# One program for all four phases of a decoder layer: the first phase joined to the second

### What is the reference?

```python
def attn(x):                                  # phase a
    q, k, v = elu(x @ Wq.T) + 1, elu(x @ Wk.T) + 1, x @ Wv.T     # 16 heads of 32
    kv_state, k_state = einsum(k, v), k.sum(tokens)
    attn_out = (q @ kv_state) / maximum(q @ k_state, 1e-6)
    local = 3-tap convolution of x over the tokens + conv_b
    return (attn_out + local) @ Wp.T + bp

def xattn(x, mem):                            # phase b; 4 heads of 128, one key/value head
    xn, mn = rmsnorm(x) * (1 + rms_scale), rmsnorm(mem) * (1 + rms_scale)
    q, k = rope(xn @ q_w) * HEAD_DIM ** -0.5, rope(mn @ k_w)
    probs = softmax(where(mem_mask, q @ k.T, MASK_FILL))
    return (probs @ (mn @ v_w)) @ out_w

x = x + attn(layernorm(x))
x = x + xattn(layernorm(x), ctx_1024)
x = x + ffn(layernorm(x))                     # phases c and d: recurrence, then output
```

### What was edited?

Phase a becomes five functions, one per engine, that run in the same block as the others; its scope, its barrier and the whole block `load_weights("bw", ...)` go away. Phase b's weights, first memory item and first x item are loaded, split and normalised in phase a's last two steps. The last item's output products, residual additions and store move from phase a's last step to step 0 of phase b; the output weight of phase b is loaded after that store and split in step 1. In each of phase a's steps with an old and a new item, the last of the four turns of x comes after the first of the four output products. Tiles and PSUM banks are placed anew, and some semaphores are merged, with the same waits.

```diff
+            bp = sb("bp", [P, D])
+            self.place = Place(nc, self.base + 1024 * 168)
+            res = sb("res", [P, T, D])
+            k = sb("k", [P, T, D])
...
-                    if old:
+                    if new and new.b == B - 1:
+                        sp.wait_ge(xT_ps.sem, xT_ps.upto(B - 1))
+                        self.b_load_mem(sp, 0)
+                        self.b_load_scale(sp)
+                        sp.wait_ge(stored.sem, stored.upto(0))
+                        sp.wait_ge(v_ps.sem, v_ps.upto(B - 1))
+                        self.b_load_x(sp, 0)
+                        sp.wait_ge(z_f.sem, z_f.upto(B - 2))
+                        self.b_load_query_weight(sp)
+                        sp.wait_ge(kq_ps.sem, kq_ps.upto(B - 1))
+                        self.b_load_memory_weight(sp)
+                        sp.wait_ge(kv_ps.sem, kv_ps.upto(B - 1))
+                        self.b_load_tables(sp)
+                    if new and old:
                         sp.wait_ge(x1_sb.sem, x1_sb.upto(old.b))
                         sp.dma_start(self.token_rows(self.x1, old.b), res[:, :, :]).then_inc(stored.sem, stored.unit)
                 pipeline(B, step)
-                sp.wait_ge(stored.sem, stored.upto(B - 1))
-
+
+            def store_last(sp):
+                sp.wait_ge(x1_sb.sem, x1_sb.upto(B - 1))
+                sp.dma_start(self.token_rows(self.x1, B - 1), res[:, :, :]).then_inc(stored.sem, stored.unit)
+            self.a_store_last = store_last
...
                         self.norm_power(pool, N, new.b + 1)
+                    if new is None:
+                        self.b_x_power(pool, 0)
                     if old:
                         for c in range(C):
...
+                    if new and new.b == B - 1:
+                        self.b_mem_power(pool, 0)
...
+                    if new is None:
+                        for c in range(C):
+                            self.b_memory_weight_high(act, c)
+                        for c in range(C):
+                            self.b_memory_high(act, c)
...
+                    if new and new.b == B - 1:
+                        for c in range(C):
+                            self.b_query_weight_high(act, c)
...
+                    if new is None:
+                        self.b_memory_low(dve, 0)
                     if old:
                         dve.wait_ge(rden_hi.sem, rden_hi.upto(old.b))
                         dve.tensor_tensor(rden_s[LOW:LOW + HEADS, :], rden[:, :], rden_s[0:HEADS, :].bitcast(F32), ALU.subtract).then_inc(rden_lo.sem, rden_lo.unit)
+                    if new is None:
+                        for c in range(1, C):
+                            self.b_memory_low(dve, c)
...
                                 z_low(c - 1)
                         z_low(C - 1)
+                    if new is None:
+                        self.b_normalise(dve)
                     if new:
...
                     for c in range(C):
                         if after and c:
                             tokens_low(after, c)
-                        if old:
-                            residual(old.b, c)
+                        if new and old:
+                            residual(dve, old.b, c)
                         if after:
                             outer_taps(after, c)
+                        if new and new.b == B - 1:
+                            self.b_norm_tile(dve, c)
+                            self.b_query_weight_low(dve, c)
+                    if new and new.b == B - 1:
+                        self.b_norm_variance(dve)
+                        for c in range(C):
+                            self.b_memory_weight_low(dve, c)
 
...
+                    if new is None:
+                        for c in range(C):
+                            self.b_turn_memory(pe, c)
                     if new:
...
                     if following(new, B):
-                        for c in range(C):
+                        for c in range(C - 1 if old else C):
                             turn_x(new.b + 1, c)
-                    if old:
+                    if new and old:
                         for t in range(T):
-                            if freed := second.freed(s, OUT + t):
-                                pe.wait_ge(*freed)
-                            bank = second.bank(OUT + t)
-                            for c in range(C):
-                                if t == 0:
-                                    pe.wait_ge(z_lo.sem, z_lo.upto(old.b, c))
-                                mm = product(pe, bank[:, :], z[:, c, t * P:(t + 1) * P], w["Wp"][:, c, :], c == 0, c == C - 1)
-                            mm.then_inc(out_ps.sem, out_ps.unit)
+                            output(pe, old.b, t)
+                            if following(new, B) and t == 0:
+                                turn_x(new.b + 1, C - 1)
...
+            def query_weight_high(act, c):
+                if c == 0:
+                    act.wait_ge(qw_in.sem, qw_in.upto(0))
+                    act.wait_ge(scale_one.sem, scale_one.upto(0))
+                act.activation(qw.high[:, c, :], raw_qw[:, c, :], ACT.Copy, scale=rms_one[:, c:c + 1]).then_inc(w_hi.sem, w_hi.unit)
+
+            def memory_weight_high(act, c):
+                if c == 0:
+                    act.wait_ge(kvw_in.sem, kvw_in.upto(0))
+                act.activation(kvw.high[:, c, :], raw_kvw[:, c, :], ACT.Copy, scale=rms_one[:, c:c + 1]).then_inc(w_hi.sem, w_hi.unit)
+
...
+            def query_weight_low(dve, c):
+                if c == 0:
+                    dve.wait_ge(scale_in.sem, scale_in.upto(0))
+                    dve.tensor_scalar(rms_one[:, :], rms_scale[:, :], 1.0, None, ALU.add).then_inc(scale_one.sem, scale_one.unit)
+                dve.wait_ge(w_hi.sem, w_hi.upto(0, QW + c))
+                dve.scalar_tensor_tensor(out=qw.low[:, c, :], in0=raw_qw[:, c, :], scalar=rms_one[:, c:c + 1], in1=qw[:, c, :].high_f32(),
+                                         op0=ALU.mult, op1=ALU.subtract).then_inc(w_lo.sem, w_lo.unit)
+
...
             def sync(sp):
-                for to, name in ((cos_q[:, :], "cos_q"), (sin_q[:, :], "sin_q"), (cos_k[:, :, :], "cos_k"), (sin_k[:, :, :], "sin_k")):
-                    view = io[name] if name.endswith("q") else io[name].rearrange("(t p) h -> p t h", p=P)
-                    sp.dma_start(to, view).then_inc(params.sem, params.unit)
-
                 def step(s, new, old, fin):
                     if fin:
                         if fin.b >= 1:
                             sp.wait_ge(stored.sem, stored.upto(fin.b - 1))
+                        else:
+                            sp.wait_ge(w_lo.sem, w_lo.upto(0))
                         sp.dma_start(res[:, :, :], self.token_rows(self.x1, fin.b)).then_inc(res_in.sem, res_in.unit)
...
+                    if s == 0:
+                        self.a_store_last(sp)
+                        sp.wait_ge(self.a_stored.sem, self.a_stored.upto(B - 1))
+                        sp.dma_start(res[:, :, :], io["L0_xattn_out_w"].rearrange("n h d -> h n d")).then_inc(ow_in.sem, ow_in.unit)
...
                         if new and 3 <= j <= 6:
                             tokens_high(j - 3)
+                        if s == 1 and 3 <= j <= 6:
+                            output_weight_high(act, j - 3)
...
                         if fin and 4 <= j <= 7:
                             residual(j - 4)
+                        if s == 0 and 4 <= j <= 7:
+                            self.a_last_residual(dve, j - 4)
+                        if s == 1 and 4 <= j <= 7:
+                            output_weight_low(dve, j - 4)
...
 
                     def keys_values(g):
                         bank = bank_of(KV + g)
+                        if s == 0 and g == 0:
+                            pe.wait_ge(w_lo.sem, w_lo.upto(0, OW - 1))
...
                         if t == 0:
                             pe.wait_ge(enc_lo.sem, enc_lo.upto(fin.b))
+                            if fin.b == 0:
+                                pe.wait_ge(w_lo.sem, w_lo.upto(0))
...
                     for j in range(J):
                         if old and j < J - 2:
                             logits(old.b, j + 2)
+                        if s == 0 and j == J - 2:
+                            pe.wait_ge(self.a_x1.sem, self.a_x1.upto(B - 1))
                         if new and j >= J - 2:
                             logits(new.b, j - J + 2)
...
                                 turn_x(j - 3)
                             if fin:
                                 out(j - 3)
+                            if s == 0:
+                                self.a_last_output(pe, j - 3)
...
-                def turn_memory(s, b, c):
-                    if freed := turns.freed(s, MEM + c):
-                        pe.wait_ge(*freed)
-                    if c == 0:
-                        pe.wait_ge(mem_n.sem, mem_n.upto(b))
```

(109 more changed lines are left out.)

169 lines of the change are left out of this document (84 added, 85 removed).

### Where does the old version spend its time?

One profiled execution on the slowest core, in us unless ns is written; L12 is line 12 of the kernel. 1 busy time (PEld: TensorE's weight loads), 2 busy tenths in 40 slices (PEclk: granted clock), 3 DMA queues, 4 the chain that ended last, 5 costly groups with the idle time before them and its releaser, 6 DMA issues.

```text
span 3298.1 us, 41166 instructions
## 1 busy us (share of the span) xinstructions
PE 3183.6 (97%) x15748; PEld 2657.2 (81%) x15748; DVE 1800.4 (55%) x3805; ACT 1352.0 (41%) x2575; POOL 1020.9 (31%) x838
## 2 busy tenths in 40 slices
PE   7999999999948999999999999999999999999998
PEld 6888888888836888888888877888888888888887
DVE  5666666657547777777777767322222232222464
ACT  4444444343426666666666654211111111212233
POOL 1323323232325656656656651000000000000143
PEclk9999999999979999999999999999999999999999
DMA  3112121212031112212112213000000000000343
GB/s 106 39 50 67 39 77 39 77 39 77 26 112 63 66 65 78 66 65 78 66 65 78 65 65 102 14 26 13 13 13 26 13 13 13 30 26 14 115 166 128
DMA packets 102867, 189.30 MB, mean 57 GB/s; under 512 B 6928, under 2 KB 13072, under 8 KB 102672
## 3 DMA queue, kind: packets, MB, share of 16 engines
q1 hardware_dynamic: 102672, 186.68, 16.7%
HBM read 136.33 MB, written 50.33 MB: 57 GB/s over the span
## 4 chain that ended last, share of the span: by engine, by line
PE 64%; DVE 2%; issue 2%; ACT 1%; POOL 1%; DMA 0%; POOLq 0%; SPq 0%; DVEq 0%; ACTq 0%
PE c_g L132 10%; PE c_g L130 10%; PE c_g L131 10%; PE b_n L130 4%; PE b_n L132 4%; PE b_n L131 4%; PE b_t L1460 3%; PE d_p L132 2%; PE d_p L130 2%; PE d_p L131 2%; PE b_l L132 1%; PE b_l L130 1%; PE b_l L131 1%; PE b_e L130 1%; PE b_e L132 1%
## 5 line engine op out<-in xcount | busy, mean ns | idle before, releaser
L1086 POOL TENSOR_SCALAR b_soft<-b_soft,b_one_in_sum 128x512 f32<-128x512 f32 x256 | 404.6, 1581 | 300.4 <-DVE b_one_in_sum L1266 300.4
L1660 ACT ACTIVATE c_gate<-c_g,c_bias 128x512 f32<-128x512 f32 x180 | 124.2, 690 | 732.0 <-PE c_g L132 732.0
L1694 DVE TENSOR_TENSOR c_gate<-c_gate,c_gate 128x512 f32<-128x512 f32 x64 | 44.3, 692 | 535.8 <-ACT c_gate L1660 535.8
L344 POOL TENSOR_TENSOR kept_scale<-c_ln_ve,minus_half 128x4 f32<-128x4 f32 x16 | 16.2, 1010 | 898.2 <-DVE c_ln_ve L336 898.2
L1285 DVE TENSOR_TENSOR b_p_lo<-b_t,b_p_hi 128x512 fp32r<-128x512 f32 x256 | 176.0, 687 | 198.6 <-ACT b_p_hi L1139 197.0
L1130 ACT ACTIVATE b_soft<-b_soft,b_minus_top 128x512 f32<-128x512 f32 x256 | 185.2, 724 | 215.8 <-DVE b_minus_top L1277 211.2
L550 ACT ACTIVATE a_elu<-a_p 128x512 f32<-128x512 f32 x128 | 76.6, 598 | 344.8 <-PE a_p L132 297.8
L1139 ACT ACTIVATE b_p_hi<-b_t 128x512 fp32r<-128x512 f32 x256 | 151.9, 593 | 93.3 <-PE b_t L1460 93.0
L1460 PE MATMUL b_t<-ident,b_soft 128*128 128x128 f32 x1024 | 157.9, 277 | 22.6 <-DVE b_p_lo L1285 19.1
L1277 DVE CUSTOM_DVE_ANT_0 b_soft<-b_l,b_mask_row 128x512 f32<-128x512 f32 x256 | 175.5, 685 | 0.0
L1878 POOL TENSOR_TENSOR d_x<-d_x,d_y 128x512 f32<-128x512 f32 x64 | 82.8, 1296 | 294.9 <-ACT d_y L1890 294.9
(11 more groups left out here) (313 smaller groups left out, 10018.0 us busy)
## 6 DMA issues: line engine op xcount, KB each, us to landing
a_x<-in_x SPq DMA_DIRECT2D x16, 1024.0 KB, 8.0
a_res<-in_x SPq DMA_DIRECT2D x16, 1024.0 KB, 6.2
x<-a_res SPq DMA_DIRECT2D x16, 1024.0 KB, 5.2
b_mem<-in_ctx SPq DMA_DIRECT2D x16, 1024.0 KB, 5.4
b_x<-x SPq DMA_DIRECT2D x16, 1024.0 KB, 5.6
b_res<-x SPq DMA_DIRECT2D x16, 1024.0 KB, 5.6
x<-b_res SPq DMA_DIRECT2D x16, 1024.0 KB, 4.3
c_x<-x SPq DMA_DIRECT2D x16, 1024.0 KB, 5.5
```

The source lines that it names most:

```text
L1086: pool.tensor_scalar(soft[:, at, :], soft[:, at, :], one_in_sum[:, at:at + 1], None, ALU.mult).then_inc(p_norm.sem, p_norm.unit)
L1660: act.activation(gate[j % 2][i][:, :], gating.banks[(3 * j + i) % 6][:, :], ACT.Tanh if g == "c" else ACT.Sigmoid, bias=added[:, i, j:j + ...
```

### How long did it take before?

| what | value |
|---|---|
| time, median of three (lowest to highest) | 3298.57 us (3297.82 to 3303.36) |
| the profiled execution: its time, its span | 3299.76 us, 3298.1 us |
| TensorE busy | 3183.6 us, 97% of the span |
| VectorE, ScalarE, GpSimd busy | 1800.4, 1352.0, 1020.9 us (55%, 41%, 31%) |
| granted TensorE clock, mean | 0.989 of full speed |

### Faster or slower?

Faster: a run takes 1.6% less time than it did.

The changed kernel takes 3248.05 us, the median of four runs (3246.17 to 3249.74); in the same comparison the kernel before takes 3299.59 us (3297.82 to 3303.36, four runs). The ratio is 0.9842, with a 95% interval of 0.9825 to 0.9859. The profiled execution took 3249.04 us, with a span of 3247.3 us against 3298.1 before.

The account below looks back on a forecast made before the run. TensorE was taken to bound phase a's steady steps, and the order of the blocks the seam. The terms 33.3 + 4.6 + 4 + 4 + 8 - 4 = 50 us off 3298.6 gave 3248.6 us, range 3236 to 3262 us.

Parts of the forecast that it names:

- The standstill of 33.3 us goes: Seam, from 950 us: TensorE's 33.3 us stop at the barrier goes, as preparation moves into steps with other engines half idle.
- 4.6 us before the first key/value products go: Seam: TensorE's 4.6 us wait for the low part of the turned memory, behind the table loads, goes.
- The turns of the first memory item fill about 4 of the 5.5 us before the spread products: Seam: memory turns, now ahead of the spread products, fill about 4 of 5.5 us TensorE waits for the reciprocal.
- a later chain there: Phase a's last step: extra ScalarE and VectorE work delays the spread chain, about 2 us added, an estimate.
- The clock gives 4 us back: Two windows after the standstill, clock 0.65 and 0.83: with TensorE kept busy, products run at full speed, about 4 us back.
- The wait for the masked key/value state, 8 us in phase a: Steady phase a: an output product ahead of the last turn of x covers 8.7 us of waits in 13 steps, about 8 us.
- The last outputs cost the same in their new place: Last item's output products, moved out of phase a's last step: same cost in their new place.
- Splitting the output weight in step 1 costs 2 us on VectorE: Output weight's splitting falls into a step where VectorE is the busy engine: about 2 us added, an estimate.
- The other side, about 3310 us: Loads and splits hold up phase a's last two steps, phase b starts late: about 3310 us; chance of slower 0.03.

### Why was the prediction right in its time, and which of its steps missed?

The main cause of the measured gain, 51.5 us (3299.59 to 3248.05), is that phase b's weights and first items are prepared in phase a's last steps. Put back behind phase a, in one program and without a meeting of the engines, the same preparation costs 27.6 us (3280.36 against 3252.8 us). The rest, by runs and by traces:

| part | by the runs, us | by the traces, us |
|---|---|---|
| preparation early and not late | 27.6 | 27.5 |
| the block boundary gone, preparation still late | 10.0 | 12.4 |
| the last item's outputs in phase b's first step | 4.7 | 2.6 |
| the last turn of x behind the first output product in phase a's steps | 12.4 | 11.8 |
| the output weight split in phase b's step 1 | -3.2 (from the trace) | -3.2 |
| the rest | | -0.3 |
| sum | 51.5 | 50.8 |

The lines of preparation, outputs and turn are differences of neighbouring runs: 3280.36 less 3252.8, 3252.8 less 3248.05, and 3260.4 with the old order of turns less 3248.05. The boundary by the runs is what then remains of 3299.59 less 3280.36, after the turn's 12.4 and the splits' 3.2, so that column adds up by construction. By the traces the three parts of the seam are the stretch from the first denominator product of phase a's last step to phase b's first logit product: 98.08 us before, 85.67 without the boundary, 58.21 with the preparation early, 55.58 with the outputs moved. Each difference carries 1 to 2 us of scatter; that stretch alone was 55.58 and 54.03 us in two kernels that are the same up to its end. The forecast was 3248.6 us. The steps one by one:

- **The standstill of 33.3 us goes.** Right: in the trace TensorE's largest wait at the seam is now 5.0 us. With the preparation behind phase a but no boundary TensorE still stood for 15.8 and 6.6 us, 22.4 of the 35.9 us (33.3 before the turns of memory, 2.7 before the key/value products) of the kernel before; the other 13.6 go with the boundary. A single meeting of all engines behind the last store, put back where the preparation was early, cost 6.6 us (3259.4 against 3252.8).
- **4.6 us before the first key/value products go.** Too large. The figure added two waits: 2.7 us at the seam went, 2.0 us belong to the second item's products and are in the trace after as well. A sum over a window must be taken apart before it is called the cost of one place.
- **The turns of the first memory item fill about 4 of the 5.5 us before the spread products,** less about 2 us for a later chain there. Missed: this wait is still 5.0 us, so 0.5 us of it went. The turns take 1.9 us in the new place and not 3.64, as the clock is up, and the spread products start 1.2 us later in the step (9.70 us after the denominator product, 8.48 before), since the low halves of the key/value weight, 1.67 us, stand ahead of the denominator on VectorE. With the preparation behind phase a they start at 8.48 us again, after a wait of 5.5 us.
- **The clock gives 4 us back.** About right, and somewhat more: the time of the seam in which TensorE did not wait fell by 5.1 us. The memory turns took 3.64 us and take 1.91, the key/value products 7.6 and 6.4 from the first start to the last, the stretch from the key turn to the first logit product 13.1 and 12.2. But the clock falls again at another place, to 0.66 from 930 to 940 us, so more could have come back.
- **The wait for the masked key/value state, 8 us in phase a.** Right mechanism, mis-sized term: 11.8 us by the traces, 12.4 by the run. The steady step went from 56.39 to 55.55 us, 0.83 us less in each of 14 steps, while the trace before shows 0.67 us of waiting in each of 13. The window from 120 to 910 us left out steps, and a stop costs more than the idle time shown.
- **The last outputs cost the same in their new place.** They cost 3 to 5 us less. Kept in phase a, TensorE waits 1.5 us for their input and 4.1 us between the turns of x in phase b's first step; moved, they lie in those gaps. That is net of the new wait told below, which came only in kernels with moved outputs.
- **Splitting the output weight in step 1 costs 2 us on VectorE.** It cost 3.2 us, and the trace puts it on ScalarE: between logit products there the time rose from 3.77 to 4.29 us where the clock was up, by the 0.52 us that one high-part copy adds to ScalarE's row ahead of the copy for which VectorE and then TensorE wait. Four copies make 2.1 us. The trace has the other 1.1 us where the clock was at 0.50 and 0.88. In two other kernels with the same splits at the same place the stretch was only 1.9 and 2.0 us longer than before the change, though the clock fell there too, some tiles earlier; so the 1.1 us are not shown to be the price of the splits. With both halves of the splits moved to the end of the step this stretch was back at its old 43.5 us, but most of it came back as waits there: up to the 24th logit product it was 2.7 us longer than before the change, and the kernel took 3249.0 us. No run moved one half alone.
- **Not foreseen at all: a new wait of 3.0 us** before the first turn of x in phase b. VectorE normalises that x beside GpSimd's four bias additions and takes 4.79 us, against 1.92 us before the change, when GpSimd stood still. With the additions held until it was done it took 1.91 us, the wait went and the kernel took 3242.9 us, 5.2 us less. So this one collision cost a tenth of the gain.
- **The other side, about 3310 us,** by loads and splits holding up phase a's last steps, did not come: these steps show no new wait of TensorE, only the 1.2 us by which the spread products start later.

The total came out within 1 us of the forecast partly by luck, because the errors cancel. The forecast has 43.9 us for the seam (33.3 + 4.6 + 4 + 4 - 2), 8 for phase a and -2 for the splits; the traces have 42.5, 11.8, -3.2 and -0.3 for the rest. At the seam, 1.9 us of the key/value wait and 1.5 of the turns' term did not come; against that stand 1.1 us more from the clock and 0.9 us not foreseen, the waits between the outputs and between the turns of x that went (1.6 and 2.3 us) less the new one of 3.0.

### What carries over to other kernels?

When two phases of a program are joined, look first at the chain of loads and small steps behind the boundary, and then at the boundary itself: here doing that chain early was worth 27.6 us, the boundary with its two meetings 10 to 12 us, and one meeting by itself 6.6 us. A product that depends on nothing can be put ahead of a short wait that comes in every step; 0.67 us of waiting was 12 us over the kernel. Before work is moved beside other work, look at what both engines read: VectorE and GpSimd working in SBUF (the on-chip memory of the tiles) at once can turn a hidden step into the one that TensorE waits for.

### What did the hardware show that I had not expected?

- VectorE's operations between SBUF tiles slow down beside GpSimd: a normalisation of 128x512 took 0.48 us alone (1.91 for four) and 1.20 us (4.79 for four) beside GpSimd's additions (1.28 us each in the median over the kernel); a subtraction of two SBUF tiles took 0.69 and 1.55 us. A VectorE subtraction or addition with one input in PSUM, where the products land, kept its 0.69 us. The Trainium skill, in "SBUF — State Buffer", section "SBUF: two separate sides", says that VectorE and GpSimd share a pair of ports as an exclusive lock, held for the whole instruction, and that it concerns VectorE operations in a two-port mode, or with two SBUF inputs against a GpSimd operation that reads SBUF; the trace agrees in that both are slowed: the four additions took 6.27 us beside the normalisation and 5.50 us behind it. The lock itself no row here shows.
- A wait of TensorE cost more here than its length. With the wait of 3.0 us taken away, the way from the denominator product to the first logit product shortened by 5.8 us (55.58 to 49.77), of which 2.7 us are the clock: from the first turn of x to the second, with twelve output products between them, 5.88 us passed with the wait and 3.20 us without it, as the products started 0.43 us apart in the one case and 0.23 in the other. The Trainium skill, in "TensorE: Matmul & The Clock Gate", section "What's actually happening", names 1.2 and 2.4 GHz as the two levels of the clock; the two spacings, nearly one to two, agree.
- TensorE's clock also fell without a long stop. In step 1 of phase b it was 0.50 from 992 to 996 us, and no wait of TensorE there was longer than 2.5 us; before the change the waits in the same stretch were up to 2.0 us and the clock stayed at 1.00. Moving the splits away did not keep it up (0.61 and 0.54 in two windows of 4 us), and there no wait was longer than 2.0 us. What decides it was not settled.
